# The attention stage with its small matmuls grouped by tile shape, a running state of 32x32 blocks, and padded queries made by scaled copies

## The chip, the cores and the metric

The kernel runs on one core of a Trainium2 chip. The metric is the device time of one execution in microseconds (us). TensorE (PE in the rows, PEld for its weight loads) does the matmuls, VectorE (DVE), ScalarE (ACT) and GpSimd (POOL) do the rest, and SyncE (SP) issues most of the transfers. Each engine works through its own queue in order; semaphores make one wait for another.

## The reference

A block in three steps on x of 8 sequences, 1024 tokens each, 256 features: half a mixture of experts, attention, half a mixture of experts again, each on a layer-normalised input and added to x.

```python
x = x + 0.5 * ffn(layernorm(x), wg, w_gate, w_down)       # 8 experts, top 2
x = x + attn(layernorm(x), Wq, bq, ..., gamma)
x = x + 0.5 * ffn(layernorm(x), wg, w_gate, w_down)

# attn: 16 heads of 16 features
decay = gamma[None, :, None, None] ** idx[None, None, :, None]
scores = einsum('bhqd,bhkd->bhqk', q, k) * causal * decay
out = einsum('bhqk,bhkd->bhqd', scores, v)                 # no softmax
return out.reshape(B, L, D) @ Wo.T + bo
```

There is no softmax, so the part of an output that comes from earlier chunks of 128 tokens is a product of the query with a running sum of k times v: one 16x16 matrix for each head, called the state here.

## The kernel before

The program has three stages in a row: the first mixture of experts (with its routing), the function `attention`, and the second mixture of experts. The change touches `attention` and one small constant; the two expert stages stay as they are.

`attention` works in chunks of 128 tokens, 64 in all, 8 to a sequence. A *slot* is the work of the inner loop for one chunk (`slot(r, j)`, j from 1 to 8; loop index r is the sequence). Four chunks make a block of 512 tokens, and t = j mod 4 is the chunk's place in its block. All five engines have the order of their slot written out by hand; nothing is scheduled. In a slot j TensorE does, in this order: the scores of chunk j (`scores`), the outputs of chunk j-1 (`outputs`), the transposed keys of chunk j+1 (`keys_by_token`), its values (`values`), at t = 0 the query projection of the next block and at t = 1 and 2 the halves of its key projection, the output projection of chunk j-1 (`result`), the addition of chunk j-1 to the state (`running_state`), and at t = 1, 2 and 3 some transposes and router logits for the next stage. Projections are done as three fp32r matmuls of high and low parts (`three`, L69 to L71).

Names: `ps_...` are banks of PSUM. `ps_w[0..3]` take the scores of four groups of heads; `ps_w[0]` also takes the values, `ps_w[1]` the transposed keys and the output projection, `ps_w[2]` and `ps_w[3]` the query and key projections. `ps_o` takes the outputs, `ps_st` the running state, `ps_t` (two banks) the transposes. `ss` are scores in SBUF, `kd` and `vx` keys and values by token, `oth` and `otl` the high and low part of an output, `x2` the finished chunk, `xr` the residual.

Matmul shapes: the profile names them rows*columns of the PE array that are used. The scores use 32*128 (four row tiles), the products of scores and values 128*32 (four column tiles), the others the full 128*128. The state is a full 128x128 block for each half of the features (`k` = 0, 1), of which `head_mask` keeps the 16x16 blocks of the diagonal; its update and its use are full matmuls.

The queries are needed twice in planes: even heads in one, odd heads in the other, zeros between. ACT and DVE make their high and low parts in `q2` (L999 and L64), and SP copies the rows of each head with 8 transfers a block from `q2` into `qx`, whose zeros POOL has written once (`expand_queries`, L894). The scores of slot t = 0 wait for these transfers.

## Time and profile before

| | us |
|---|---|
| runs | 2296.48, 2298.66, 2299.32 (median 2298.66) |
| profiled execution, its own time | 2295.93 |
| span of the profile, first to last instruction | 2294.2 |

| engine | busy us | share of the span |
|---|---|---|
| PE | 2057.3 | 90% |
| PEld | 1796.4 | 78% |
| DVE | 1402.2 | 61% |
| POOL | 1211.8 | 53% |
| ACT | 831.7 | 36% |

Busy time is the time in which an engine has an instruction in work; for PE, whose matmuls overlap, it says little of how close it is to its limit. The page's 40 slices place the attention stage between about 915 and 1440 us. The transfers into `qx` appear there as 136 issues of 128 KB from SP, landing after 4.3 us at the median.

### The profile page before, as it was taken

What the parts mean: (1) busy time and instruction counts of PE and PEld (TensorE: products, weight loads), DVE (VectorE), ACT (ScalarE), POOL (GpSimd) and SP (SyncE); (2) the same over time, 40 slices, a digit from 0 to 9 for tenths busy, and PEclk for the clock granted to TensorE, in tenths of its full rate; (3) what the DMA queues carried; (4) which work ended last, traced back from release to release, by engine and by line L of the source; (5) the groups of instructions that cost most, each with busy time, mean ns of one, the idle gap of its engine ahead of it and who ended that gap; (6) DMA issues with size and microseconds to landing.
All of it is one profiled execution on the core that took longest, in us unless ns stands there. A gap on an engine that the chain in (4) does not pass through costs nothing. (4 is left out here: it accounts for less than half of the span.)

```text
span 2294.2 us, 43575 instructions
## 1 busy us (share of the span) xinstructions
PE 2057.3 (90%) x16381; PEld 1796.4 (78%) x16381; DVE 1402.2 (61%) x3053; ACT 831.7 (36%) x1582; POOL 1211.8 (53%) x1058
## 2 busy tenths in 40 slices
PE   5379999999999994789999999459999999999996
PEld 4269999999998993577777777249989999999996
DVE  6856565665656654566666666855665656656655
ACT  4423332332333322444444454332332323323332
POOL 5176666666766665344444544244545444545444
PEclk9789999999999997899999999789999999999998
DMA  7722332433333333344444444432424333334233
GB/s 257 137 69 46 79 82 45 82 51 78 83 46 83 80 48 71 65 102 110 103 98 90 102 110 101 76 66 41 85 43 82 82 46 83 76 53 79 48 78 43
DMA packets 153525, 183.45 MB, mean 80 GB/s; under 512 B 34800, under 2 KB 131312, under 8 KB 153328
## 3 DMA queue, kind: packets, MB, share of 16 engines
q0 software_dynamic: 54272, 70.08, 19.3%
q1 hardware_dynamic: 98240, 102.39, 18.0%
q10 hardware_dynamic: 976, 10.50, 1.4%
q8 instruction: 22, 0.36, 0.1%
q14 instruction: 15, 0.12, 0.0%
HBM read 114.36 MB, written 61.21 MB: 77 GB/s over the span
## 5 line engine op out<-in xcount | busy, mean ns | idle before, releaser
L667 ACT ACTIVATE f_gelu<-f_ps_up 128x512 f32<-128x512 f32 x514 | 307.3, 598 | 974.0 <-PE f_ps_up L71 974.0
L712 DVE CAST f_gh<-f_gelu 128x512 fp32r<-128x512 f32 x514 | 234.0, 455 | 572.8 <-ACT f_gelu L667 569.6
L69 PE MATMUL f_ps_out<-f_wdh,f_gh 128*128 128x256 f32 x2048 | 574.9, 281 | 4.7 <-DVE f_gl L64 4.5
L70 PE MATMUL f_ps_out<-f_wdh,f_gl 128*128 128x256 f32 x2048 | 572.1, 279 | 0.0
L71 PE MATMUL f_ps_out<-f_wdl,f_gh 128*128 128x256 f32 x2048 | 570.6, 279 | 0.0
L69 PE MATMUL f_ps_up<-f_xh,f_wgh 128*128 128x512 f32 x1028 | 412.8, 402 | 5.7 <-DVE f_xl L64 5.7
L69 PEld LDWEIGHTS f_ps_out<-f_wdh,f_gh 128*128 128x128 f32 x2048 | 385.6, 188 | 34.0 <-DVE f_gl L64 11.9
L71 PE MATMUL f_ps_up<-f_xl,f_wgh 128*128 128x512 f32 x1028 | 408.2, 397 | 0.0
L70 PE MATMUL f_ps_up<-f_xh,f_wgl 128*128 128x512 f32 x1028 | 408.1, 397 | 0.0
L70 PEld LDWEIGHTS f_ps_out<-f_wdh,f_gl 128*128 128x128 f32 x2048 | 384.7, 188 | 22.9
L71 PEld LDWEIGHTS f_ps_out<-f_wdl,f_gh 128*128 128x128 f32 x2048 | 385.3, 188 | 0.0
L64 DVE TENSOR_TENSOR f_gl<-f_gelu,f_gh 128x512 fp32r<-128x512 f32 x514 | 363.1, 706 | 17.7
L952 POOL TENSOR_TENSOR a_ss<-a_ss,causal 128x512 f32<-128x512 f32 x130 | 163.9, 1283 | 225.9 <-ACT a_ss L1012 225.9
L656 POOL DMA_INDIRECT after_moe<-f_rows,f_idx_acc x128 | 218.8, 1710 | 56.2 <-issue 29.2
L656 POOL DMA_INDIRECT out_rows<-f_rows,f_idx_acc x128 | 210.4, 1644 | 56.7 <-issue 29.3
L71 PEld LDWEIGHTS f_ps_up<-f_xl,f_wgh 128*128 128x128 f32 x1028 | 193.8, 188 | 46.5
L69 PEld LDWEIGHTS f_ps_up<-f_xh,f_wgh 128*128 128x128 f32 x1028 | 193.9, 189 | 30.7 <-DVE f_xl L64 6.5
L70 PEld LDWEIGHTS f_ps_up<-f_xh,f_wgl 128*128 128x128 f32 x1028 | 194.4, 189 | 23.6
L619 POOL DMA_INDIRECT f_xg<-dispatch_rows,f_idx_row x128 | 134.0, 1047 | 57.7 <-issue 29.9
L619 POOL DMA_INDIRECT f_xg<-in_x,f_idx_row x128 | 127.3, 995 | 57.0 <-issue 29.3
L619 POOL DMA_INDIRECT f_xg<-token_gates,f_idx_row x128 | 132.3, 1034 | 40.4 <-issue 40.4
L652 POOL COPY f_idx_acc<-f_slot_acc 128x4 int32 x64 | 15.7, 245 | 212.6 <-DVE f_rows L707 212.2
(232 smaller groups left out, 3144.4 us busy)
## 6 DMA issues: line engine op xcount, KB each, us to landing
f_wg_raw<-in_w_gate SPq DMA_DIRECT2D x18, 1024.0 KB, 5.0
f_wd_raw<-in_w_down SPq DMA_DIRECT2D x18, 1024.0 KB, 8.5
a_qx<-a_q SPq DMA_DIRECT2D x136, 128.0 KB, 4.3
a_xb<-after_moe SPq DMA_DIRECT2D x20, 512.0 KB, 3.8
a_xr<-after_moe SPq DMA_DIRECT2D x18, 512.0 KB, 5.8
r_x<-in_x SPq DMA_DIRECT2D x16, 512.0 KB, 9.2
out_rows<-a_x SPq DMA_DIRECT2D x16, 512.0 KB, 3.0
dispatch_rows<-a_x SPq DMA_DIRECT2D x16, 512.0 KB, 5.2
```

The source lines that it names most:

```text
L64: return nc.vector.tensor_tensor(out, full, high.bitcast(F32), ALU.subtract)
L69: nc.tensor.matmul(out, ah, bh, start=first, stop=False)
L70: nc.tensor.matmul(out, al, bh, start=False, stop=False)
L71: return nc.tensor.matmul(out, ah, bl, start=False, stop=final)
L619: nc.gpsimd.indirect_dma_start(xg[s][:, t, cols], None, source, bass.IndirectOffsetOnAxis(ap=idx, axis=0)).then_inc(gathered[s], 16)
L652: nc.gpsimd.tensor_copy(idx_acc[:], slot_acc[:, bass.ds(n * TPB, TPB)]).then_inc(idx_set, 1)
L656: nc.gpsimd.indirect_dma_start(acc, bass.IndirectOffsetOnAxis(ap=idx_acc[:, t:t + 1], axis=0), rows[s][:, t, :], None, compute_op=ALU.add) ...
L667: nc.scalar.activation(g[s][:], ps_up[s][:], ACT.Gelu).then_inc(g_ready, 1)
L712: nc.vector.tensor_copy(gh[s][:], g[s][:]).then_inc(gh_ready, 1)
L952: nc.gpsimd.tensor_tensor(heads, heads, c["causal"][:].unsqueeze(1).to_broadcast([P, 2 * KD, CH]), ALU.mult).then_inc(masked, 1)
```

## The change

- **Order by kind.** TensorE's slot now has the scores, then all 16 products of scores and values (`outputs_within`), then the 8 products with the state (`outputs_before`), then the 8 updates of the state (`running_state`), then everything that uses the full array. Before, each `k` had a full matmul with the state and eight column tiles, and the update stood behind the output projection.
- **State of 32x32 blocks.** `state` is 128 x KD x 32: of each group of 32 features the 32x32 block that holds two heads, masked by `pair_mask`. It is used by 32*32 matmuls (row group g and column group g for g = 0 to 3, all writing the bank `ps_o`), and updated by 128*32 matmuls with 32 moving columns.
- **A bank of its own.** `ps_t` is cut from two banks to one and filled in halves of two chunks; the freed bank `ps_r` takes the transposed keys, the output projection and the router logits. The scores therefore no longer wait for the last reader of `ps_w[1]`.
- **Queries.** ACT (L996 of the changed kernel) and DVE (L1121) write the high and low parts straight into `qx`, with `pair_mask` as a scale of each partition that is 1 or 0: four instructions of 128x512 on each engine in a block, where one of 128x1024 stood. `q2`, the transfers and the zeroing of `qx` are gone.
- **Spread work.** The query projection is one half in t = 0 and one in t = 1; the output transposes for the next stage go in t = 0 and 1, those of the normalised input in t = 2 and 3. The copy of the logits moves from DVE to ACT, and `root` moves to the head of ACT's slot t = 0.

The diff, cut to its core:

```diff
+            nc.vector.tensor_reduce(c["pair_mask"][:], c["head_mask"][:].rearrange("p (g d) -> p d g", d=PAIR), AX_X, ALU.add)
...
-        state = several(2, "state", [P, KD, P])
+        state = several(2, "state", [P, KD, PAIR])
...
-        ps_t = ps("ps_t", [P, KD, BLK])
+        ps_t = ps("ps_t", [P, KD, 2, P])
         ps_w = [ps(f"ps_w{i}", [P, BLK]) for i in range(NSUB)]
-        ps_o = ps("ps_o", [P, 4, CH])
-        ps_st = ps("ps_st", [P, KD, P])
+        ps_r = ps("ps_r", [P, BLK])
+        ps_o = ps("ps_o", [P, KD, CH])
+        ps_st = ps("ps_st", [P, KD, PAIR])
...
 # ACT
-            def high_queries(b, s):
-                act.wait_ge(q_taken, 2 * b + 2)
-                nc.scalar.copy(q2[:, 0], qt[s][:]).then_inc(qh_ready, 1)
+            def high_queries(b, s, k):
+                act.wait_ge(q_taken, 2 * b + k + 1)
+                for odd in range(2):
+                    last = nc.scalar.activation(qx[s][:, 0, k, odd, :], qt[s][:, k, :], ACT.Copy,
+                                                scale=c["pair_mask"][:, odd * HD:odd * HD + 1])
+                last.then_inc(qh_ready, 1)
...
             def slot(r, j, first=False):
                 q, b, s, t = place(r, j)
                 if t == 0:
-                    turned(b + 1, 1 - s)
+                    root(b + 2)
+                if t in (1, 2):
+                    high_queries(b + 1, 1 - s, t - 1)
+                scores(q, j % 2)
+                keys_by_token(q + 1, (j + 1) % NV)
+                if t < 2 and not first:
+                    rows3(b - 1, t)
+                if t >= 2:
+                    turned(b + 2, s, t - 2)
                 if t == 3:
-                    by_expert(b - 1)
-                scores(q, j % 2)
+                    logits_out(b - 1)
                 if not first:
                     heads(q - 1, (j - 1) % 2)
-                keys_by_token(q + 1, (j + 1) % NV)
-                if t == 0:
-                    high_queries(b + 1, 1 - s)
-                    root(b + 2)
-                if t == 1:
-                    keys(b + 1, 1 - s, 0)
-                    normalised(b + 2, s, 0)
                 if t == 2:
-                    rows3(b - 1)
-                    keys(b + 1, 1 - s, 1)
-                if t == 3:
-                    normalised(b + 2, s, 1)
+                    by_expert(b - 1)
+                if t in (1, 2):
+                    keys(b + 1, 1 - s, t - 1)
+                if t in (0, 2):
+                    normalised(b + 2, s, t // 2)
...
 # DVE
+            def low_queries(b, s, k):
+                dve.wait_ge(qh_ready, 2 * b + k + 1)
+                for odd in range(2):
+                    last = nc.vector.scalar_tensor_tensor(qx[s][:, 1, k, odd, :], qt[s][:, k, :],
+                                                          c["pair_mask"][:, odd * HD:odd * HD + 1],
+                                                          qx[s][:, 0, k, odd, :].bitcast(F32), ALU.mult, ALU.subtract)
+                last.then_inc(ql_ready, 1)
...
-                nc.vector.tensor_tensor(state[i % 2][:], ps_st[:], c["head_mask"][:].unsqueeze(1).to_broadcast([P, KD, P]),
+                nc.vector.tensor_tensor(state[i % 2][:], ps_st[:], c["pair_mask"][:].unsqueeze(1).to_broadcast([P, KD, PAIR]),
...
             def slot(ch, r, j, first=False):
                 q, b, s, t = place(r, j)
-                if t == 1:
-                    roots_in(ch, b + 2)
-                if j >= 2 and not first:
-                    running_state(r, j - 2)
                 scores(q, j % 2)
-                if t == 0:
-                    turned(b + 1, 1 - s)
+                if t in (1, 2):
+                    low_queries(b + 1, 1 - s, t - 1)
+                if j <= NR - 1 and not first:
+                    running_state(r, j - 1)
+                if t >= 2:
+                    turned(b + 2, s, t - 2)
                 if not first:
                     heads(q - 1, (j - 1) % 2)
                 values(q + 1, (j + 1) % NV)
                 if t == 0:
-                    queries(b + 1, 1 - s)
-                if t == 1:
-                    low_queries(b + 1, 1 - s)
+                    roots_in(ch, b + 2)
+                if t in (0, 1):
+                    queries(b + 1, 1 - s, t)
                 if not first:
                     projected(ch, r, j - 1)
...
 # TensorE
             def scores(r, j, first):
                 pe.wait_ge(vx_ready, q + 1)
-                pe.wait_ge(kd_ready, q + 1)
                 if not first:
-                    pe.wait_ge(x2_ready, q)
+                    pe.wait_ge(ss_act, 2 * q)
                 if t == 0:
                     pe.wait_ge(kl_ready, 2 * b + 2)
-                    pe.wait_ge(qx_in[s], 16 * HH * turns(r, j // TPB))
-                if t == 1:
-                    pe.wait_ge(q_taken, 2 * b + 4)
+                    pe.wait_ge(ql_ready, 2 * b + 2)
+                if t in (1, 2):
+                    pe.wait_ge(q_taken, 2 * b + 2 + t)
...
+            def outputs_before(r, i):
+                for k in range(KD):
+                    for g in range(NSUB):
+                        rows = slice(32 * g, 32 * g + 32)
+                        last = nc.tensor.matmul(ps_o[rows, k, :], state[(i - 1) % 2][rows, k, :],
+                                                qt[s][rows, k, t * CH:(t + 1) * CH], start=False, stop=(k == KD - 1),
+                                                skip_group_check=True)
+                last.then_inc(o_done, 1)
...
             def slot(r, j, first=False):
                 scores(r, j, first)
                 if not first:
-                    outputs(r, j - 1)
-                pe.wait_ge(ss_dve, 2 * q + 2)
+                    outputs_within(r, j - 1)
+                    if j >= 2:
+                        outputs_before(r, j - 1)
+                    if j <= NR - 1:
+                        running_state(j - 1)
+                pe.wait_ge(kd_ready, q + 1)
+                if not first:
+                    pe.wait_ge(x2_ready, q)
                 keys_by_token(nxt, (j + 1) % TPB, (j + 1) % NV)
...
+                if t == 3:
+                    pe.wait_ge(xtl_ready, 2 * b + 5)
+                    turn_rows(b + 2, 1)
+                    pe.wait_ge(kd_ready, q + 2)
+                    nc.tensor.transpose(ps_r[:, D:D + P], lt[:], c["ident"][:]).then_inc(lg_done, 1)
...
+                pe.wait_ge(ss_dve, 2 * q + 1)
                 values(nxt, (j + 1) % TPB)
+                if t in (0, 1):
+                    pe.wait_ge(ss_act, 2 * q + 1 + t)
+                    queries(1 - s, t)
...
                     result(q - 1, (j - 1) % 2)
-                    if j <= NR - 1:
-                        running_state(j - 1)
```

On TensorE the middle of slot t = 3 in the changed loop shows the new grouping. First the kernel before, from the last scores of the slot to the next slot's scores (`a_ps_o<-a_qt,a_state` uses the state, `a_ps_st` updates it, `woh,a_oth` begins the output projection):

```order
L1254 MATMUL a_ps_w<-a_qx,a_kh 128x256 x4
L1268 MATMUL a_ps_o<-a_qt,a_state 128x128
L1272 MATMUL a_ps_o<-a_ss,a_vx 32x128 x8
L1268 MATMUL a_ps_o<-a_qt,a_state 128x128
L1272 MATMUL a_ps_o<-a_ss,a_vx 32x128 x8
L1279 MATMUL a_ps_w<-ident,a_kt 128x128 x2
...
L71 MATMUL a_ps_w<-wol,a_oth 128x256
L1301 MATMUL a_ps_st<-a_vx,a_kd 128x128 x2
L1340 MATMUL a_ps_o<-ident,a_lt 128x128
L1214 MATMUL a_ps_t<-ident,a_xn 128x128 x8
```

The same stretch of the changed kernel:

```order
L1273 MATMUL a_ps_w<-a_qx,a_kh 128x256 x4
L1299 MATMUL a_ps_o<-a_ss,a_vx 32x128 x16
L1284 MATMUL a_ps_o<-a_qt,a_state 32x128 x8
L1332 MATMUL a_ps_st<-a_vx,a_kd 32x32 x8
L1308 MATMUL a_ps_r<-ident,a_kt 128x128 x2
L1229 MATMUL a_ps_t<-ident,a_xn 128x128 x4
L1369 MATMUL a_ps_r<-ident,a_lt 128x128
...
L72 MATMUL a_ps_r<-wol,a_oth 128x256
```

The update of the state has moved ahead of the output projection, the transposes and the logits too, and the output projection is now the last work of the slot.

On DVE, the slot t = 0 (`a_x` is the finished chunk, `a_xb` the rows of a later block whose statistics are taken). In the kernel before, from the end of slot t = 3 on:

```order
L1081 BN_AGGR a_mv<-a_st 128x2 x4
L1083 TENSOR_SCALAR a_sd<-a_mv 128x4
L1153 COPY logits<-a_ps_o 128x32
L1127 TENSOR_TENSOR a_state<-a_ps_st,head_mask 128x256
L1119 TENSOR_TENSOR a_ss<-a_ps_w,causal 128x512 x2
L64 TENSOR_TENSOR a_xtl<-a_ps_t,a_xth 128x1024
L64 TENSOR_TENSOR a_otl<-a_ps_o,a_oth 128x256
L1113 TENSOR_TENSOR a_vx<-a_ps_w,a_bv_r 128x8x2x16
L1102 SCALAR_TENSOR_TENSOR a_qt<-a_ps_w,a_bq_c,decay 128x512 x2
L1141 TENSOR_TENSOR a_x<-a_ps_w,a_xr 128x256
```

In the changed kernel:

```order
L1092 BN_AGGR a_mv<-a_st 128x2 x4
L1094 TENSOR_SCALAR a_sd<-a_mv 128x4
L1135 TENSOR_TENSOR a_ss<-a_ps_w,causal 128x512 x2
L1143 TENSOR_TENSOR a_state<-a_ps_st,pair_mask 128x64
L65 TENSOR_TENSOR a_otl<-a_ps_o,a_oth 128x256
L1129 TENSOR_TENSOR a_vx<-a_ps_w,a_bv_r 128x8x2x16
L1102 RECIPROCAL a_rs<-a_sd 128x4
L1103 SCALAR_TENSOR_TENSOR a_nm<-a_mv,a_rs 128x4
L1114 SCALAR_TENSOR_TENSOR a_qt<-a_ps_w,a_bq_c,decay 128x512
L1157 TENSOR_TENSOR a_x<-a_ps_r,a_xr 128x256
```

The state's mask follows the scores and is a quarter as long; the low part of the transposed input has left this slot; the reciprocals have come in ahead of the query eviction, of which one half is left here.

## Rows read from the trace of the kernel before

**Rows 1.** Windows, one sequence: us, busy of PE, PEld, DVE, ACT, POOL; clock; DMA share; GB/s

```profile
1259.50:1321.50 62.00, 56.73 (x734) 46.35 (x734) 39.75 (x98) 30.09 (x59) 29.91 (x22) 1.00 0.44 101
```

**Rows 2.** Timeline of PE: start us, busy us, instruction, count, [idle before <- releaser]

```profile
1259.50 0.39 PE L1254 MATMUL a_ps_w<-a_qx,a_kh 32*128 32x256 f32 x4 [0.61 <-DVE a_x L1141]
1260.42 1.08 PE L1272 MATMUL a_ps_o<-a_ss,a_vx 128*32 128x128 f32 x32
1262.65 0.44 PE L1279 MATMUL a_ps_w<-ident,a_kt 128*128 128x128 f32 x2 [1.15 <-DVE a_ss L1119]
...
1273.14 0.61 PE L1301 MATMUL a_ps_st<-a_vx,a_kd 128*128 128x128 f32 x4
1273.68 0.65 PE L162 MATMUL a_ps_o<-a_xt,wgc 128*32 128x128 f32 x16
1274.25 0.39 PE L1254 MATMUL a_ps_w<-a_qx,a_kh 32*128 32x256 f32 x4
...
1280.06 1.04 PE L1214 MATMUL a_ps_t<-ident,a_xn 128*128 128x128 f32 x8
1281.03 0.39 PE L1254 MATMUL a_ps_w<-a_qx,a_kh 32*128 32x256 f32 x4
...
1282.83 0.49 PE L1268 MATMUL a_ps_o<-a_qt,a_state 128*128 128x128 f32 x2 [0.82 <-DVE a_state L1127]
1283.25 0.65 PE L1272 MATMUL a_ps_o<-a_ss,a_vx 128*32 128x128 f32 x16
1283.82 0.49 PE L1268 MATMUL a_ps_o<-a_qt,a_state 128*128 128x128 f32 x2
...
1284.82 0.44 PE L1279 MATMUL a_ps_w<-ident,a_kt 128*128 128x128 f32 x2
1285.01 0.36 PE L69 MATMUL a_ps_w<-wvh,a_xth 128*128 128x256 f32 x1
...
1285.80 0.40 PE L69 MATMUL a_ps_w<-a_xth,wqh 128*128 128x512 f32 x1
...
1288.61 0.28 PE L69 MATMUL a_ps_w<-woh,a_oth 128*128 128x256 f32 x1
...
1289.31 0.61 PE L1301 MATMUL a_ps_st<-a_vx,a_kd 128*128 128x128 f32 x4
1290.18 0.39 PE L1254 MATMUL a_ps_w<-a_qx,a_kh 32*128 32x256 f32 x4 [0.26 <-DVE a_x L1141]
```

**Rows 3.** Waits of PE in the same sequence: us in total, times, longest

```profile
PE a_ps_o L1268 <- DVE a_state L1127: 3.2, 5, 0.8
PE a_ps_w L1254 <- DVE a_x L1141: 1.5, 3, 0.6
PE a_ps_w L1279 <- DVE a_ss L1119: 1.1, 1, 1.1
```

**Rows 4.** Timeline of DVE: from a finished chunk's addition to the variances

```profile
1279.70 0.42 DVE L1141 TENSOR_TENSOR a_x<-a_ps_w,a_xr 128x256 f32<-128x256 f32 x1 [0.50 <-PE a_ps_w L71]
...
1282.12 0.17 DVE L1083 TENSOR_SCALAR a_sd<-a_mv 128x4 f32<-128x4 f32 x1
```

**Rows 5.** Groups by form on ACT: busy us, mean ns, idle before

```profile
L1012 ACT COPY a_ss<-a_ps_w 128x512 f32<-128x512 f32 x130 | 69.9, 589 | 36.2 <-PE a_ps_w L1254 36.2
L691 ACT ACTIVATE f_rows<-f_ps_out,f_gate 128x256 f32<-128x256 f32 x128 | 53.8, 471 | 41.9 <-PE f_ps_out L71 41.9
...
L1020 ACT COPY a_kd<-a_ps_w 128x256 f32<-128x256 f32 x66 | 24.6, 373 | 11.2 <-PE a_ps_w L1279 11.2
```

**Rows 6.** Groups by form on DVE

```profile
L1119 DVE TENSOR_TENSOR a_ss<-a_ps_w,causal 128x512 f32<-128x512 f32 x130 | 83.4, 683 | 17.5 <-PE a_ps_w L1254 17.4
L1102 DVE SCALAR_TENSOR_TENSOR a_qt<-a_ps_w,a_bq_c,decay 128x512 f32<-128x512 f32 x36 | 27.0, 751 | 32.0 <-PE a_ps_w L71 32.0
L1127 DVE TENSOR_TENSOR a_state<-a_ps_st,head_mask 128x256 f32<-128x256 f32 x56 | 23.5, 420 | 0.0
```

**Rows 7.** Timeline, the first scores of the stage

```profile
938.65 0.59 PE L1254 MATMUL a_ps_w<-a_qx,a_kh 32*128 32x256 f32 x4 [8.03 <-DMA a_qx<-a_q]
```

More of the change, by code:

```diff
@@ L37 @@
 CH = 128
+PAIR = 2 * HD
 NEG = -3.0e38
@@ L1055, in _ @@
                 normalised(0, 0, half)
-            turned(0, 0)
+            for half in range(2):
+                turned(0, 0, half)
             root(1)
@@ L1059, in _ @@
                 normalised(1, 1, half)
-            high_queries(0, 0)
+            for k in range(KD):
+                high_queries(0, 0, k)
             for k in range(KD):
                 keys(0, 0, k)
+            for half in range(2):
+                turned(1, 1, half)
             keys_by_token(0, 0)
@@ L1266, in outputs @@
                 for k in range(KD):
-                    if i > 0:
-                        nc.tensor.matmul(ps_o[:, k, :], state[(i - 1) % 2][:, k, :], qt[s][:, k, t * CH:(t + 1) * CH],
-                                         start=True, stop=False, skip_group_check=True)
                     for odd in range(2):
@@ L1319, in slot @@
                 keys_by_token(nxt, (j + 1) % TPB, (j + 1) % NV)
-                values(nxt, (j + 1) % TPB)
-                if t == 0:
-                    pe.wait_ge(xtl_ready, b + 2)
-                    for k in range(KD):
-                        pe.wait_ge(ss_act, 2 * q + k + 1)
-                        queries(1 - s, k)
-                if t in (1, 2):
-                    pe.wait_ge(ss_act, 2 * q + t)
-                    keys(1 - s, t - 1)
+                if t < 2 and not first:
+                    if t == 0:
+                        pe.wait_ge(xtl_ready, 2 * b + 4)
+                    else:
+                        pe.wait_ge(xt3_ready, 2 * b + 1)
+                    turn_rows3(b - 1, 1 - s, t)
@@ L1343, in _ @@
-            turn_rows(0)
-            pe.wait_ge(xtl_ready, 1)
+            for half in range(2):
+                if half == 1:
+                    pe.wait_ge(xtl_ready, 1)
+                turn_rows(0, half)
+            pe.wait_ge(xtl_ready, 2)
             for k in range(KD):
@@ L1349, in _ @@
                 keys(0, k)
-            turn_rows(1)
+            for half in range(2):
+                if half == 1:
+                    pe.wait_ge(xtl_ready, 3)
+                turn_rows(1, half)
             pe.wait_ge(kt_ready, 2)
```

169 lines of the change are left out of this document (86 added, 83 removed).

## The prediction

> **What bounds the kernel now.** I read the slices of the page first, to find the attention stage, then the windows, the timeline of TensorE, the waits, and the groups by form. Only the attention stage changes, so the rest of the span is kept as it is. In it the pattern is periodic: one sequence of eight slots takes 62.0 us, at the full granted clock of 2.4 GHz, and TensorE is busy for 56.7 of them while DVE has 39.8, ACT 30.1 and POOL 29.9 [rows 1]. So TensorE's queue sets the pace, and what counts is how long it takes and where it stands still. It stands still for 5.8 us a sequence: 3.2 for the masked state, 1.5 for the addition that frees `ps_w[1]`, 1.1 for the score eviction that frees the same bank [rows 3].
>
> Now the phases, from start to start [rows 2]. Scores: 0.92 (1259.50 to 1260.42). One matmul with the state, two passes: 0.42. Eight column tiles, two passes each: 0.57 (1283.25 to 1283.82). Thirty-two passes in a row without a wait are busy 1.08, sixteen are busy 0.65, so sixteen more cost 0.4 and a group ends with about 0.2 that its length does not explain. That 0.2 stands at each change of tile shape (0.1 before the column tiles of L162: the update's 4 passes take 0.54 there and 0.44 otherwise). Keys by token 0.19, values 0.79, one half of a query projection 1.40 (12 matmuls in 2.81), output projection 0.70, eight transposes 0.97, router logits 0.57.
>
> **The change on TensorE.** Before: 2 x (0.42 + 0.57) + 0.44 for the update = 2.43. After: 32 passes of column tiles 0.75 + 0.2; the use of the state, sixteen passes of 32x32 blocks, 0.375 + 0.2; the update, sixteen passes with 32 moving columns, 0.5.
>
> The last two are in no row. The blocks (g, g) use different row groups and different column groups. If they overlap as the four row tiles of the scores and the four column tiles of the outputs do, sixteen passes cost what they cost there, 0.375. If they run one by one, they cost 16 x 0.11 (a full pass of 128 columns: eight transposes in 0.97 less 0.1) = 1.75. I take 0.375, since both known kinds of tile overlap [rows 2], and keep 1.75 as a rival. For the update the ends are 0.2 (the switch alone) and 0.57 (as column tiles with 128 columns); I take 0.5, near the upper row, since its weight loads are as many.
>
> The Trainium skill (TensorEngine Tiling (Array Packing), Restrictions and Gotchas, Gotcha 1) says that different row tiles cannot access the same PSUM bank at once. The scores' row tiles write four banks, but the new blocks all write `ps_o`. By that rule the sum would have 1.75 where I have 0.375; the rival below prices it from rows.
>
> TensorE's own work in a slot is then 0.92 + 0.95 + 0.57 + 0.5 + 0.19 + 0.44 (half the transposes) + 0.79 + 0.70 + 0.1 = 5.2, and with what a slot adds: t = 0 (one query half) 6.6, t = 1 (a query and a key half) 8.0, t = 2 (a key half, logits and a switch) 7.2, t = 3 (one transpose) 5.3. Two blocks are 54.1, less 0.57 (no use of the state at j = 1) and 0.5 (no update at j = 8): 53.0, against 62.0.
>
> **The three waits** lose their reasons. The mask is a quarter as long (0.42 [rows 6] to about 0.25) and has the rest of the slot; the scores no longer read or wait for `ps_w[1]`. What is late next? The output projection is now the last work of a slot, with nothing behind it. Before, the update, a transpose and eight more stood behind it (1.5 us), and they covered DVE's tail: addition, statistics, variances. That tail lasts 2.6 us at t = 3 (1279.70 to 1282.29) [rows 4] and now starts when the next slot does.
>
> *Slot t = 3.* TensorE reaches the end of the keys at 3.15 and of the transposes at 3.6. ACT copies keys 0.37 [rows 5], to 3.8, then the transposed half (0.55, as 128x512 of L1012) to 4.4, the logits (0.2) to 4.6, the outputs 0.37 to 5.0. DVE then has the low half (0.68 as L1119 [rows 6]) to 5.1 and the low outputs (0.42) to 5.55. The output projection can start at 5.6, where TensorE would be free at 4.5. Slot: 5.6 + 0.7 + 0.1 = 6.45.
>
> *Slot t = 0.* DVE's tail runs to 2.7. `root` heads ACT's queue and waits for it, and the score copies (2 x 0.55) are queued behind: 2.95 to 4.05; then keys 4.4, transposed half 5.0, outputs 5.35. DVE: scores 1.3 to 4.0, mask, low outputs 5.8, values 6.2, reciprocals 0.4 to 6.6, query eviction 0.75 [rows 6] to 7.35. The scores of t = 1 wait for that eviction, as it frees `ps_w[2]`. Slot: 7.4.
>
> *Slots t = 1 and 2.* TensorE is the longest: 8.05 and 7.5 (a wait of 0.25 for the key copy before the logits).
>
> *Scaled copies.* ACT: a copy of 128x256 costs 373 ns, with a scale from an operand 471 [rows 5]; so 128x512 costs 0.59 + 0.1 = 0.7, four are 2.8 a block, where one of 128x1024 stood (about 1.0). DVE: 0.75 [rows 6], four are 3.0. They stand in t = 1 and 2, where the slots are 8.05 and 7.5 and DVE's whole list in t = 2 is 1.3 + 1.5 + 0.25 + 0.68 + 0.42 + 0.42 + 1.05 + 0.75 = 6.4. TensorE hides them. Without that cover they would cost 1.4 each slot. The removed transfers gain nothing inside: no wait for them is among the three.
>
> Sum: 7.4 + 8.05 + 7.5 + 6.45 = 29.4, two blocks 58.8, less 0.55 at j = 1 = 58.25. That is 3.75 less than 62.0, over 8 sequences **30**.
>
> **Start and end.** The first scores waited 8.0 us for the transfers [rows 7]. Now they wait for DVE, which has four scaled copies (3.0) and two transposed halves (1.4) ahead of the statistics and the first values. I take a gain of 2; the bounds are 0 and 8. At the end half of the last transposes is already done: 0.5. Together 32.5 from the profiled 2295.93 gives 2263.4; the median of the runs shown is 2.7 above the profiled execution, so the forecast is 2298.66 - 32.5 = **2266**.
>
> **The rivals.**
> - *TensorE alone bounds.* The chains in t = 0 and 3 are shorter than I laid them. Then a sequence takes 53.0: 8 x 9.0 + 2.5 = 74, 2224. For it: DVE's busy share is 64% now [rows 1]. Against: both chains are made of durations in rows, in fixed queues.
> - *Blocks one by one, slower than before.* The use of the state costs 1.75 instead of 0.375. The outputs, ACT's key copy and all behind them come 1.37 later in five of the seven slots that use the state; in the two of t = 0 ACT is late by 0.65 anyway, so 0.72. Per sequence 5 x 1.37 + 2 x 0.72 = 8.3, in all 66: 2332. It turns the sign once the sixteen passes take over 1.05 (32.5 / 66 of 1.37, added to 0.375). For it: all write one bank. Against: each writes its own 32 partitions.
> - *The evictions bound.* Each handover between ACT and DVE is longer than its row, or the scaled copies delay the scores, so that the gain is half or less. With 0.25 more in every slot: 16 us back, 2282; with 0.5 more: 2298. For it: DVE's list of 6.4 in a slot of 7.5, with two waits for ACT inside. Against: TensorE has slack in none of these but t = 0 and 3, where only known copies stand.
>
> **How the numbers follow.** A measurement of this kernel can tell about 0.2%, 4.6 us, from no change. Forecast 52% (its own range, with each of the two chains off by up to 0.4 a slot, is 13 either way: 2253 to 2279), TensorE alone or nearly so 15%, evictions 19% (13% still faster by over 0.2%, 5% within it, 1% slower), blocks one by one 13%, something else that costs 1%. Faster is then 52 + 15 + 13 = 80%, the same 5%, slower 15%. The range takes in most of the first three: 2236 to 2294 leaves out 5% below and 15% above.
>
> **What would show it.** In the changed profile the eight block matmuls should stand within 0.6 us of each other to the next phase (right) or 1.9 (one by one). The mask's wait should be gone. TensorE should wait in slot t = 3 before the output projection for the low outputs, about 1.1, and at the start of slot t = 1 for the query eviction, about 0.8. Slots should read 7.4, 8.05, 7.5, 6.45. Wrong would be: waits in t = 1 or 2 over 0.5, or none in t = 0 and 3.

## The result: 2294.4 us, and where the forecast's 32 us went

The changed kernel takes 2294.36 us (median of 13 runs, 2289.4 to 2298.2), the kernel before 2299.03 on the same chips (13 runs, 2296.48 to 2300.64). The ratio is 0.998, 95% interval 0.9972 to 0.9987: a gain of 4.7 us where 32.5 were forecast, and just above the range's upper end of 2294. The profiled executions are level, 2296.2 us for the changed kernel and 2294.2 for the kernel before, because the changed kernel's profile is of its longest run (2298.2 us).

Two parts of the page of the changed kernel already differ from before. Its third section, by queue (packets, MB, share of 16 engines):

```profile
q1 hardware_dynamic: 87360, 84.55, 12.9%
...
q8 instruction: 87, 1.43, 0.3%
```

and the same lines of the kernel before:

```profile
q1 hardware_dynamic: 98240, 102.39, 18.0%
...
q8 instruction: 22, 0.36, 0.1%
```

The first line is the change as meant: 17.8 MB of query transfers are gone. The forecast took no account of the second. Queue 8 brings the engines their instructions, in packets of 16 KB, and four times as many of them arrive. In the trace they come in the attention stage, nine for each sequence, where in the kernel before they end with the loop's first sequence.

One sequence as windows of the changed kernel, from its first scores to the next sequence's (columns as in [rows 1]):

```profile
1258.94:1321.86 62.92, 55.45 (x899) 44.97 (x899) 45.97 (x103) 32.51 (x70) 32.72 (x22) 0.98 0.23 71
```

It is 62.9 us long where [rows 1] has 62.0 and the forecast 58.25. It is the shortest of the six that begin and end at a return of the loop: they are 62.9 to 65.3, 64.2 in the mean. The granted clock is below 1.00. What TensorE waits for in seven sequences (us in total, times, longest):

```profile
PE a_ps_w L1273 <- issue: 21.9, 7, 3.4
PE a_ps_r L70 <- issue: 13.1, 22, 0.7
PE a_ps_st L1332 <- issue: 12.7, 7, 2.7
PE a_ps_w L1273 <- ACT a_kt L1003: 3.5, 21, 0.2
PE a_ps_w L1273 <- DVE a_qt L1114: 2.3, 8, 0.3
```

None of the three waits of [rows 3] is left. In their place stand two that no engine ends ("issue"), each once in a sequence: in the mean 3.1 us before the scores (L1273) and 1.8 us in the middle of the state's update (L1332), at a place where TensorE waits for no semaphore. The timeline of TensorE shows the place of both, the return of its loop from the eighth slot to the first:

```profile
1255.15 0.35 PE L70 MATMUL a_ps_r<-woh,a_oth 128*128 128x256 f32 x1
...
1258.94 0.59 PE L1273 MATMUL a_ps_w<-a_qx,a_kh 32*128 32x256 f32 x4 [2.85 <-issue]
...
1260.52 1.80 PE L1299 MATMUL a_ps_o<-a_ss,a_vx 128*32 128x128 f32 x32
1262.15 0.29 PE L1332 MATMUL a_ps_st<-a_vx,a_kd 128*32 128x32 f32 x11
1264.05 0.26 PE L1332 MATMUL a_ps_st<-a_vx,a_kd 128*32 128x32 f32 x5 [1.61 <-issue]
```

The trace's record of the loop's branch starts at 1255.23, packets of queue 8 start at 1256.18 and 1261.58, and sixteen update passes are cut in two, 11 and 5, in the middle of one group. Windows of TensorE alone over the same stretch (length, busy, granted clock, DMA share, GB/s):

```profile
1258.94:1262.15 3.21, 3.21 (x57) 0.52 1.00 288
1262.15:1266.00 3.85, 2.24 (x38) 1.00 0.21 72
```

After it has stood for 2.85 us TensorE works at the lower of its two levels (a granted clock of 0.52 in this window) for 3.2 us, and the scores take 1.58 us instead of 0.92. The granted clock falls at each of the seven returns, for 3.4 to 10.2 us.

### The profile page after: what moved, and what is told of

Its sections match the earlier page's. It is cut to its first block and busy times, and to the rows that moved or that the text cites. A ratio compares the mean times of both kernels' runs of the same rounds, so it can differ in the third digit from the quotient of the medians.

```text
span 2296.2 us, 46463 instructions
## 1 busy us (share of the span) xinstructions
PE 2055.6 (90%) x17715; PEld 1791.8 (78%) x17715; DVE 1451.9 (63%) x3107; ACT 853.8 (37%) x1685; POOL 1211.7 (53%) x1057
## 5 line engine op out<-in xcount | busy, mean ns | idle before, releaser
L714 DVE CAST f_gh<-f_gelu 128x512 fp32r<-128x512 f32 x514 | 242.1, 471 | 570.3 <-ACT f_gelu L669 567.4
L70 PE MATMUL f_ps_out<-f_wdh,f_gh 128*128 128x256 f32 x2048 | 575.1, 281 | 4.9 <-DVE f_gl L65 4.7
L70 PE MATMUL f_ps_up<-f_xh,f_wgh 128*128 128x512 f32 x1028 | 413.0, 402 | 5.6 <-DVE f_xl L65 5.6
L70 PEld LDWEIGHTS f_ps_out<-f_wdh,f_gh 128*128 128x128 f32 x2048 | 385.8, 188 | 34.7 <-DVE f_gl L65 12.7
L65 DVE TENSOR_TENSOR f_gl<-f_gelu,f_gh 128x512 fp32r<-128x512 f32 x514 | 357.8, 696 | 17.7
L946 POOL TENSOR_TENSOR a_ss<-a_ss,causal 128x512 f32<-128x512 f32 x130 | 182.7, 1426 | 231.1 <-ACT a_ss L1011 231.1
L70 PEld LDWEIGHTS f_ps_up<-f_xh,f_wgh 128*128 128x128 f32 x1028 | 193.7, 188 | 30.2 <-DVE f_xl L65 6.4
L621 POOL DMA_INDIRECT f_xg<-token_gates,f_idx_row x128 | 126.6, 989 | 40.4 <-issue 40.4
```

Source lines behind the costliest of these rows:

```text
L65: return nc.vector.tensor_tensor(out, full, high.bitcast(F32), ALU.subtract)
L70: nc.tensor.matmul(out, ah, bh, start=first, stop=False)
L621: nc.gpsimd.indirect_dma_start(xg[s][:, t, cols], None, source, bass.IndirectOffsetOnAxis(ap=idx, axis=0)).then_inc(gathered[s], 16)
L714: nc.vector.tensor_copy(gh[s][:], g[s][:]).then_inc(gh_ready, 1)
L946: nc.gpsimd.tensor_tensor(heads, heads, c["causal"][:].unsqueeze(1).to_broadcast([P, 2 * KD, CH]), ALU.mult).then_inc(masked, 1)
```

## What the code of a loop has to do with it

```profile
L1410 PEldq COMPARE_BRANCH  x8: 76/3604/3880, 997.3 to 1447.2; - x8
```

```profile
L1355 PEldq COMPARE_BRANCH  x8: 76/208/237, 1006.7 to 1441.2; - x8
```

A taken branch lasts 0.2 us before and 3.3 to 3.9 us in the changed kernel. In each of the seven returns a packet of queue 8 starts 0.9 to 1.6 us after the branch, and the branch ends 1.3 to 1.5 us after this packet has come.

The Trainium skill (Runtime: NRT & Kernel Launch, Instruction fetch mechanics) describes such a thing: TensorE's instruction memory has 2048 places filled in blocks of 256, and a taken branch whose target is not in the current window of two blocks forces a fetch before execution goes on. The branch, the packets and the gap above agree in kind. The size of that window does not agree, and the measurement decides: the 1527 instructions of the kernel before are more than two such blocks and bring no packets after the first sequence. Nor would the 2048 places alone tell the two kernels apart, as 1884 instructions would fit, and here they are fetched in every sequence.

## Experiments

All times are medians over several rounds beside the kernel before on the same chip.

**The loop written out.** All else is the changed kernel.

```diff
-            with pe.Fori(0, B) as r:
+            for r in range(B):
                 for j in range(1, NR + 1):
                     slot(r, j)
```

> The changed kernel with TensorE's loop over the 8 sequences written out (8 copies of the body, no branch back; the other engines keep their loops). Theory 1, code: TensorE's loop body grew from 1528 to 1884 instructions (matmul passes and their weight loads 1460 to 1796, the rest waits and register work), it is loaded anew for each sequence (87 packets of 16 KB on the instruction queue against 22 before), and TensorE stands at the branch and in the stretch behind it. Then the slot j=8 falls from 9.3-9.9 to 6.8 us, j=1 from 10.6-12.8 to 7.5, a sequence from 64.2 to about 56.9, and the kernel is 8 x 7.3 = 50 to 58 us shorter than the changed kernel: about 2240. Theory 2, a dependency: the scores of j=1 wait for another engine, by a semaphore that the profile does not name; then writing out changes nothing: 2294. Theory 3, the narrow matmuls: the stall of 1.6 us within the state's update at j=1 belongs to 32-column matmuls at the lower clock; then it stays, and only the wait at the branch may go: 2270.

Measured: 2245.29 us (2243.8 to 2246.48), ratio 0.9765 (0.9749 to 0.9782). One sequence in windows of this kernel:

```profile
1169.00:1225.60 56.60, 53.32 (x897) 43.33 (x892) 45.27 (x102) 32.05 (x71) 32.74 (x22) 1.00 0.25 76
```

It is 56.6 us long at the full clock, the gaps are gone, and 49 us with them. Queue 8 still brings 74 packets, and no gap goes with them: here the fetching costs nothing as long as the code is read straight on. The other engines keep their loops, and their evictions are as before, so the rival is out.

**The same for the kernel before**, whose body is not fetched again.

> The kernel before with TensorE's attention loop written out, as in the first experiment. Theory 1 (code): its body of 1527 instructions stayed loaded and nothing stood at the branch, so there is nothing to gain: 2299 within 5 us; code packets rise from 22 to about 60. If writing out a loop gives something by itself (register work on TensorE's queue, shorter waits), this shows it: up to 20 us less.

Measured: 2297.75 us, ratio 0.9992 (0.9982 to 1.0001). In this kernel writing out the loop is worth nothing.

**The changed kernel with the full 128x128 state**, in the order by kind and with the scaled copies; the body has 1548 instructions.

```diff
-                    for g in range(NSUB):
-                        rows = slice(32 * g, 32 * g + 32)
-                        last = nc.tensor.matmul(ps_o[rows, k, :], state[(i - 1) % 2][rows, k, :],
-                                                qt[s][rows, k, t * CH:(t + 1) * CH], start=False, stop=(k == KD - 1),
+                    last = nc.tensor.matmul(ps_o[:, k, :], state[(i - 1) % 2][:, k, :],
+                                            qt[s][:, k, t * CH:(t + 1) * CH], start=False, stop=(k == KD - 1),
```

(The update likewise, and the mask is 128 columns wide again.)

> The changed kernel with the state as full 128x128 matmuls again (2 for the use, 2 for the update, mask of 128 columns), order by kind and everything else kept. TensorE's loop body is 1548 instructions. Theory 1, code: as long as the body of before, it stays loaded: no code packets from the third sequence on, j=8 and j=1 lose their stalls (7.3 a sequence), and the phases cost 0.25 more in 7 slots of a sequence (use 0.57 to 0.64, update 0.26 to 0.44 and more): 2294 - 56 + 14 = about 2252. Theory 2, dependency: the stalls stay, the phases cost more: 2305. Theory 3, narrow matmuls: the stall in the update goes (1.6 a sequence), the one at the branch stays: 2294 - 13 + 14 = 2295.

Measured: 2253.45 us (2251.69 to 2254.94), ratio 0.9802 (0.9786 to 0.9818). Queue 8 is back at 22 packets. So with the loop kept, the 32x32 blocks make this kernel 41 us slower. Against this run the changed kernel written out is 8 us faster (2245.29 against 2253.45); the full state was not run written out, and in the kernel before writing out gave nothing.

**Only the update at full size** (body 1716 instructions).

> The changed kernel with only the update of the state by two full matmuls (and the mask 128 wide); its use keeps the eight 32x32 blocks, read from the diagonal of the full state. TensorE's body is 1716 instructions and touches 7 or 8 packets. Theory 1: with one loaded ahead that is 8 or 9; if 8, all stay loaded, few code packets and no stall: 2245 to 2252 (phases: update 0.44 for 0.26 in 7 slots, 10 us, less a change of shape, so about 2250). If 9, as in the changed kernel, up to 2290.

Measured: 2292.51 us, ratio 0.9967 (0.9956 to 0.9979), with 86 packets: this body is fetched again too. It has one gap in a sequence instead of two (21.4 us over 7 before the scores, nothing in the update). Of the two cases of the expectation it is the second, nine packets a sequence, 2.5 us above its 2290. The bound lies between 1548 and 1716 instructions in these kernels.

**Moving the code.** 128 and 240 semaphore increments ahead of the attention stage on TensorE, which move the loop against whatever blocks it is fetched in.

> The changed kernel with 128 semaphore increments (on a semaphore that nobody waits for) ahead of TensorE's attention work, so that the loop body stands half a code packet (16 KB, 256 instructions) later; the work in the loop is the same. Theory 1 in the form 'what counts is how many packets the body touches': 1884 instructions touch 8 or 9 packets by where they start; then the stalls either go (about 2240) or there is one more packet a sequence (10 instead of 9). In the form 'the size alone counts', and by theories 2 and 3: as the changed kernel within 5 us, 2294, with 9 packets a sequence.

> The changed kernel with 240 semaphore increments ahead of TensorE's attention work: counted modulo a packet of 256 instructions the loop now lies 16 instructions earlier than in the changed kernel, in the place where the loop of the block-state-alone kernel lay (its end 10 earlier than that of the changed kernel), which loaded as many packets (9 a sequence) and did not stand. Theory 1a: what counts is how far the branch back lies into its packet, that is, whether the packet with the loop's start has been given up for one loaded ahead by the time the branch is taken; then the stall goes although the packets stay 9 a sequence: about 2245 plus 2 for the increments. Theory 1b: a body of 1884 instructions stands wherever its touched packets plus one exceed 8: 2294, stalls of 7 us a sequence.

Measured: 2319.51 us, ratio 1.0086 (1.0069 to 1.0103), and 2311.0, ratio 1.0054 (1.0036 to 1.0072). Both expectations missed by the time. Of the first, one sign came, the tenth packet in a sequence, and neither of its times (2240, or 2294); the second had 2247 or 2294. Part of the loss is no matter of the loop: the first scores start at 942.65 and 961.33 instead of 934.16, as the increments themselves stand on TensorE's path. From the first slot's scores to the last slot's it is 520.5 and 492.9 us, against 507.4 for the changed kernel. With 128 the scores meet a gap twice in a sequence, and the timeline has the second in the middle of the scores, behind their first four passes:

```profile
PE a_ps_w L1273 <- issue: 52.7, 14, 4.8
```

```profile
1206.61 0.39 PE L1273 MATMUL a_ps_w<-a_qx,a_kh 32*128 32x256 f32 x4 [3.01 <-issue]
1211.40 0.58 PE L1273 MATMUL a_ps_w<-a_qx,a_kl 32*128 32x256 f32 x4 [4.40 <-issue]
```

With 240 the second gap is smaller than the 12.7 us of the changed kernel and stands farther back, before a transpose:

```profile
PE a_ps_t L1229 <- issue: 7.0, 6, 2.2
```

The place of the second gap tells what it is. From the branch to it the trace has 140 TensorE instructions in the changed kernel, 12 with 128 increments and 156 with 240, the same in each of seven returns. That is 128 fewer, and 16 more, which is 256 less 240: the gap stands where a piece of 256 instructions ends, and 256 instructions to a packet of 16 KB are 64 bytes each. In the changed kernel's seven returns the matmuls go on 1.2 to 1.6 us after the second packet has come, as the branch ends 1.3 to 1.5 us after the first. So the second gap is the wait for the second packet, and the body of the changed kernel begins 116 instructions into its first one. None of the three places is free of the gap at the branch.

How long the second gap is depends on when the second packet starts. In the changed kernel it is 3.8 to 5.4 us after the first one has come, and by then the transfers of the finished block have begun, 2.5 us after the branch. In the kernel before with the 32x32 blocks (below) these transfers begin 4.9 us after the branch, behind the second packet, and it starts 2.0 to 2.2 us after the first. That the transfers hold it up fits both, but no run moved them by themselves.

**The kernel before with nothing but the 32x32 blocks** (body 1863 instructions; in each half of the features their eight uses stand behind the column tiles, where the full matmul stood ahead of them).

> The kernel before with the state of 32x32 blocks alone (8 matmuls for the use, 8 for the update, narrow mask; for each half of the features the block matmuls stand behind the column tiles); order of the slot, banks and transfers as before. TensorE's loop body is 1863 instructions instead of 1527. Theory 1, code: the stalls of the changed kernel appear here too, some 60 further code packets, 5 to 7 us a sequence: 2299 + 40 to 56, less up to 10 for shorter phases = about 2340. Theory 2, dependency in the changed order: no stall here, 2290 to 2299. Theory 3, narrow matmuls: a stall within the update of up to 1.6 us a sequence, 2299 to 2312.

Measured: 2281.3 us (2278.44 to 2282.62), ratio 0.9924 (0.9908 to 0.9941). This contradicted my theory as it stood. The body is as long, queue 8 brings the same 87 packets, nine in a sequence, and yet TensorE's waits hold no "issue", and the blocks gain 17.7 us:

```profile
PE a_ps_o L1271 <- DVE a_state L1129: 21.6, 39, 0.9
PE a_ps_w L1256 <- DVE a_x L1143: 8.6, 15, 1.0
PE a_ps_w L1284 <- DVE a_ss L1121: 7.3, 7, 1.2
```

What differs is how far the sequencer is ahead of TensorE when it reaches the branch. From the branch's record to the first scores of the next sequence, seven returns each:

```
kernel                     body   fetched   branch's own   queued work     branch to
                                  again     record, us     left there, us  scores, us
before                     1527   no        0.21 to 0.24   3.4             4.02 to 4.06
full state, by kind        1548   no        0.21 to 0.23   0.8             1.10 to 1.14
changed                    1884   yes       3.34 to 3.88   0.9             3.71 to 4.25
its update at full size    1716   yes       3.37 to 3.65   0.9             3.75 to 4.07
before with 32x32 blocks   1863   yes       3.29 to 3.87   3.4             3.96 to 4.40
```

In the kernel before, the branch is issued 3.4 us before TensorE is through with the queued work: most of the query projection (2.6 us) and the output projection (0.9) are still to do. Behind them its scores wait another 0.6 us for DVE's addition. In the changed kernel the output projection is the last work of a slot and waits for DVE's low part of the outputs, so the sequencer stands at that semaphore and has 0.9 us of work queued when it comes to the branch. There DVE's low part,

```profile
1254.56 0.42 DVE L65 TENSOR_TENSOR a_otl<-a_ps_o,a_oth 128x256 fp32r<-128x256 f32 x1 [1.08 <-ACT a_oth L1015]
```

ends at 1254.98, the branch comes at 1255.23, and TensorE's last projection ends at 1256.1. With a refetch it takes 3.7 to 4.2 us from the branch to the scores; the queued work hides 0.9 of it here. In the kernel before with 32x32 blocks it and the wait for DVE hide nearly all of it: the gap before the scores is 0.6 to 1.0 us there, and 0.6 without a refetch. The theory became: the gap is the fetch less the sequencer's lead. Four more kernels put it to the test.

**More lead, nothing else.** In the last slot of a sequence the output projection takes the outputs of the slot before, which are long there. The work is the same, but one chunk in eight gets the projection of the chunk before it, so this kernel's output is wrong there.

```diff
-                    result(q - 1, (j - 1) % 2)
+                    result(q - 1 - j // NR, (j - 1 - j // NR) % 2, j // NR)
```

> The changed kernel, but the output projection of the last of the eight iterations of a sequence multiplies the head outputs of the iteration before it, which are long there, so TensorE's sequencer does not have to stand at the semaphore of VectorE's low part (released at 1254.98 in the changed kernel, 0.25 us before the loop's branch at 1255.23). One chunk in eight of the result is therefore the wrong one; the work is the same. The loop's body keeps its 1884 instructions. Theory (the stall at the branch is the time from the branch to the first matmul of the refetched body, 3.7 us, less the work that is already queued behind the sequencer): the sequencer is now released by ScalarE's key copy at 1253.76, 1.2 us earlier, so the branch comes about 1.2 us earlier and the gap of 2.85 us before the scores falls to 1.5 to 1.8; 8 times 1.1 to 1.3 is 9 to 11 us: about 2284 us, 2280 to 2288. Rival (the gap is a fixed cost of a body that has to be fetched again, wherever the sequencer stands): no change, 2294 within 2, as the output projection itself starts no earlier than now.

Measured: 2271.09 us (2267.93 to 2273.85), ratio 0.9876 (0.9856 to 0.9895). Its waits of TensorE:

```profile
PE a_ps_r L70 <- issue: 13.3, 22, 0.7
PE a_ps_w L1273 <- issue: 12.5, 7, 2.1
PE a_ps_st L1332 <- issue: 7.2, 7, 1.9
```

The gap before the scores falls from 3.1 to 1.8 us as expected, while branch to scores stays at 3.65 to 4.22. The gain is 23 us where I had put 10: the second gap shrinks too (1.8 to 1.0), and the granted clock falls in two of the seven returns instead of in all. The second packet starts 2.1 to 3.6 us after the first has come instead of 3.8 to 5.4, and the finished block's transfers begin 3.8 us after the branch instead of 2.5, as the account above would have it. Two returns of this kernel, windows of TensorE behind a gap of 1.96 and of 1.55 us (the length of the gap does not decide by itself, as the clock stays at the full level behind the longest one, 2.13 us):

```profile
1178.24:1181.50 3.26, 3.26 (x56) 0.51 1.01 300
1058.01:1061.30 3.29, 2.25 (x72) 1.00 0.95 311
```

The rival of a fixed cost is out: the body is fetched as before (87 packets) and the time is not.

**Half the returns.** Two sequences written out in one iteration, 3766 instructions.

> The changed kernel with two sequences written out in one iteration of TensorE's loop: a body of 3766 instructions, run four times. By the theory that the stall belongs to the branch back (first matmuls of a body that is no longer there) and that code streams without a stall otherwise, half of the stalls and of the slow clock behind them go: half of the 49 us between the loop and the written-out version, about 2270 us, 2264 to 2276. If a longer body stalled in more places as it streams, 2290 or more.

Measured: 2264.21 us (2262.42 to 2265.83), ratio 0.9844 (0.9827 to 0.9861). The gap before the scores comes three times instead of seven, at every second sequence:

```profile
PE a_ps_w L1273 <- issue: 9.2, 3, 3.2
```

**A reordering for the third wait of the changed kernel**, `L70 <- issue`, 0.6 us before the output projection in three slots of a sequence. On ACT and DVE the copies of the head outputs go ahead of those of the transposed rows (with them the copy of the logits on ACT and that of the values on DVE); with the loop, and with it written out. The cut shows ACT first, then DVE.

```diff
                 keys_by_token(q + 1, (j + 1) % NV)
+                if not first:
+                    heads(q - 1, (j - 1) % 2)
                 ...
                 if t >= 2:
                     turned(b + 2, s, t - 2)
-                if not first:
-                    heads(q - 1, (j - 1) % 2)
```

> The same reordering of the two copies in the changed kernel with its loop. By the theory of the sequencer's lead it gains twice: the 13 us of waits before the output projection (22 times 0.6), and about 0.6 us at each of the 8 branches, as the last output projection is released 0.6 us sooner and the branch comes sooner by as much: 2294 less 13 less 5 is 2276, 2270 to 2283. If the stall at the branch does not depend on when the sequencer arrives there, 2281 (13 only). If the wait before the output projection has another cause, 2289 to 2296.

> The written-out version of the changed kernel (2245 us), with the head outputs' two copies moved ahead: on ScalarE the high part before the copies of the transposed rows and the logits' copy before those, on VectorE the low part and the values' copy before the low part of the transposed rows. Meant for the wait of 0.7 us that TensorE has before the output projection in three iterations of each sequence (9.9 us over 15 places in six sequences of the written-out kernel). If that wait is for the low part of the head outputs, it goes: 8 sequences times 1.7 to 2.0 us, about 2231 us, 2227 to 2237. If the wait is for something else (the bank, the logits' copy) or if the moved copies hold the next transposes instead, 2243 to 2250.

Measured with the loop: 2279.46 us (2274.1 to 2281.01), ratio 0.991 (0.9893 to 0.9928). The wait is gone and 15 us with it. Between 2276 (with more lead) and 2281 (without) the time does not decide, but the trace does:

```profile
PE a_ps_w L1273 <- issue: 17.8, 7, 2.8
PE a_ps_st L1332 <- issue: 16.2, 7, 3.3
```

The branch has 1.3 us of queued work instead of 0.9, and the gap before the scores falls from 3.1 to 2.5 us, by the 0.6 that were expected, so the lead counts here too. The second gap takes it back (1.8 to 2.3). Written out: **2235.44 us** (2234.66 to 2237.41), ratio 0.9719 (0.9703 to 0.9736), the fastest kernel of the study, 59 us below the changed one with the same arithmetic. Its sequence and what TensorE still waits for:

```profile
1106.16:1161.65 55.49, 52.98 (x898) 43.75 (x899) 46.42 (x104) 32.25 (x71) 32.63 (x22) 1.00 0.26 78
```

```profile
PE a_ps_w L1273 <- POOL a_kl L939: 10.6, 16, 0.8
PE a_ps_w L1273 <- ACT a_kt L1003: 4.8, 29, 0.2
PE a_ps_w L1273 <- DVE a_qt L1114: 3.4, 15, 0.2
```

TensorE is busy for 53.0 of 55.5 us.

**The scaled copies alone**, put in the kernel before where its copies stood, transfers gone.

> The kernel before with the padded queries made by scaled copies alone (four of 128x512 on ACT in slot t=0, four on DVE in slot t=1, in the places of the old ones; no transfers, no q2, no zeroing), everything else as before. By my sum: the start gains 2 to 5 us of the 8 waited for transfers, and inside the copies hide: ACT 1.8 more in t=0, DVE 1.7 more in t=1: 2294 to 2297. Rival: DVE's 1.7 in t=1 delays the additions and masks that TensorE waits for in t=1 and t=2 (5.8 us a sequence of such waits were there already): 1 us a block, 2299 + 10 = 2309.

Measured: 2352.8 us (2349.74 to 2353.5), ratio 1.0233 (1.0216 to 1.025): 54 us slower, where I had expected 2294 to 2297, or 2309 by the rival. TensorE's waits of this kernel, then one place on DVE:

```profile
PE a_ps_o L1263 <- DVE a_state L1122: 29.4, 34, 1.9
PE a_ps_w L1249 <- DVE a_x L1136: 29.3, 26, 2.4
PE a_ps_w L1274 <- DVE a_ss L1114: 11.2, 6, 1.9
```

```profile
1297.08 4.83 DVE L1100 SCALAR_TENSOR_TENSOR a_qx<-a_qt,pair_mask,a_qx 128x512 fp32r<-128x512 f32 x4
1301.83 0.41 DVE L1136 TENSOR_TENSOR a_x<-a_ps_w,a_xr 128x256 f32<-128x256 f32 x1
```

Four copies, 4.8 us (three of 0.74 and one of 2.84), stand ahead of the addition that frees the scores' bank, which the next scores wait for: the slots of t = 1 are 10.8 and 12.1 us instead of 7.65 and 8.3, 7 us a sequence. In the changed kernel they stand two by two in t = 1 and t = 2, and the banks they would hold up are others. So the copies are not free by themselves; two by two in the old order they were not tried.

## Why the forecast was wrong

*The step that failed* is the sum itself: it has terms for TensorE's passes, the waits and the two chains, and none for the length of the code. The prediction counts sixteen weight loads with the sixteen passes of the update, but prices them only by their time on TensorE. Price: the changed kernel less its written-out version, 49.1 us. By the traces a sequence with a return takes 64.2 us and one written out 56.6, 7.6 more. Of these 3.1 stand before the scores and 1.8 in the update. The other 2.7, and 0.4 of a wait for DVE that the gap covers, go to the lower clock, an estimate. (Seven times 7.6 is 53 and not 49, as the profile is of the changed kernel's longest run.) The prediction's own sign of being wrong, a wait of over 0.5 in t = 1, came: the gap in the update stands there with 0.8 to 2.7. The rivals had none of it; the time came near the case of "evictions bound" for a reason that is not in that case.

Point by point, for the rest:

- *The blocks overlap*: right. One slot of the changed kernel:

```profile
1278.26 1.08 PE L1299 MATMUL a_ps_o<-a_ss,a_vx 128*32 128x128 f32 x32
1279.27 0.64 PE L1284 MATMUL a_ps_o<-a_qt,a_state 32*32 32x128 f32 x16
1279.84 0.33 PE L1332 MATMUL a_ps_st<-a_vx,a_kd 128*32 128x32 f32 x16
1280.10 0.44 PE L1308 MATMUL a_ps_r<-ident,a_kt 128*128 128x128 f32 x2
```

  Sixteen block passes take 0.57 us to the next phase, as forecast (0.575), not 1.95. Four row tiles write one PSUM bank, each its own 32 partitions, and do not queue for it. The Trainium skill (TensorEngine Tiling (Array Packing), Restrictions and Gotchas, Gotcha 1) says that row tiles cannot use one bank at once; the measured 0.57 us decides otherwise for this form. The update takes 0.26 instead of 0.5: mis-sized, in the kernel's favour.
- *The three waits go*: right. *What comes in their place*: a wait before the output projection of 0.7 us in t = 3 (forecast 1.1) and one for the query eviction of 0.3 to 0.5 at the start of t = 1 (0.8), both in the named places, and in one of the two slots t = 2 a third, of 0.35 before the output projection, that was not forecast.
- *The slots*: t = 0, 1, 2, 3 were forecast at 7.4, 8.05, 7.5, 6.45. Away from the loop's return the changed kernel has 6.77, 8.0, 7.5 to 7.9, 6.3. The chain of t = 0 was laid 0.6 too long, that of t = 3 by 0.2. A sequence without gaps takes 56.6, not 58.25.
- *DVE's scaled copy at 0.75*: mis-sized. In the changed kernel's stage its median is 1.75 (next section). TensorE hides it, as the prediction said of the copies; had it not, it would have cost twice what was put down.
- *Start and end*: the first scores come 4.5 us earlier (934.16 against 938.65 in [rows 7]; 2 was taken), and from the last slot's scores to the end of the span it is 3.3 us less (0.5).

With the loop out of the way these misses add up to a gain of 53.7 us where 32.5 were forecast. The changed kernel kept 4.7 of it.

## What the runs showed of the hardware

**Code that is fetched again.** 1527 and 1548 instructions of a TensorE loop stay; 1716, 1863 and 1884 are fetched anew in each iteration, 9 packets of 16 KB. The branch is then recorded with 3.3 to 3.9 us instead of 0.2, and from it to the first matmul it takes 3.65 to 4.4 us, against 1.1 where the body stays and little work is queued. A second gap can follow where the next packet's 256 instructions begin. The number of packets follows from where the body lies: in the changed kernel, 116 instructions into a packet, 1884 instructions touch eight packets and nine are brought; with 128 increments they touch nine and ten are brought; two sequences in one iteration touch 16 and 17 are brought. By the same count 1716 instructions touch eight and 1548 touch seven. That up to seven and the one brought ahead stay is an estimate from these counts; the bodies between 1548 and 1716 were not tried.

**A copy on DVE that doubles beside POOL.** All of the scaled low copies in the attention stage, first of the changed kernel, then of the kernel before with the scaled copies (ns min/median/max):

```profile
L1121 DVE SCALAR_TENSOR_TENSOR a_qx<-a_qt,pair_mask,a_qx x56: 739/1754/1828, 972.6 to 1402.9; 128x512 fp32r<-128x512 f32 x56
```

```profile
L1100 DVE SCALAR_TENSOR_TENSOR a_qx<-a_qt,pair_mask,a_qx x52: 737/744/2889, 984.4 to 1406.9; 128x512 fp32r<-128x512 f32 x52
```

Same instruction, same operands. In the second kernel 39 of the 52 take 0.74: 31 that meet no POOL instruction and eight that started ahead of the one they meet. The other 13 take 1.6 to 2.9, such as one at 1230.12 that takes 2.85 while POOL adds a bias to 128x1024:

```profile
1229.48 2.95 POOL L928 TENSOR_TENSOR a_xr<-a_xr,a_bo_r 128x1024 f32<-128x1024 f32 x1 [1.50 <-DMA a_xr<-after_moe]
```

In the changed kernel each stands beside POOL's masking of the scores, and seven of the 56 took 0.74, each started 0.06 us ahead of POOL's, which then took 1.8 where 1.3 is its usual time. The Trainium skill (SBUF — State Buffer, Who interferes with whom) says that a DVE instruction with two SBUF inputs contends with a GpSimd instruction that reads SBUF. The traces agree. DVE's score eviction, which has one of its two inputs in PSUM, has a median of 0.68 in the changed kernel as in the kernel before. No run took POOL's work away to prove it.

## What to carry to other kernels

Before splitting matmuls into small tiles inside a hardware loop, count the instructions of the loop's body per engine, weight loads too, and look at the instruction queue's packets in the profile. Here a body of 1548 stayed and one of 1716 did not. If the body no longer stays, either write the loop out (here 49 us) or let the last work before the branch be work that waits for nothing, so that the sequencer runs ahead. The marks of it are a gap called "issue" at the loop's return and a branch that lasts microseconds; "issue" elsewhere can be a plain wait, as the one before the output projection was. And a copy that is free in one place of a queue (two by two behind the scores) can cost 54 us in another (four ahead of the addition that frees a bank).
